# Transposed x for twelve of sixteen pairs: read from a second input layout

### What does this kernel compute?

```python
# x: (4, 4096, 2048) f32
state  = einsum('blh,hr->blr', x, Ws)            # Ws, Wa: (2048, 256)
action = einsum('blh,hr->blr', x, Wa)
q_values = einsum('bir,bjr->bij', state, action) / 16
weights  = softmax(where(causal, q_values, -inf))
out = einsum('bij,bjh->bih', weights, x)
x = layernorm(x + out @ Wo.T + bo)
# then the gated network with a Hadamard transform of its 8192 hidden values:
hidden = fwht(silu(x @ W1.T) * (x @ W3.T))
x = layernorm(x + hidden @ W2.T)
```

### What was edited?

Pairs 0 to 3 are transposed on TensorE as before. For pairs 4 to 15 the host hands over x a second time in transposed layout (`xt`), and the kernel loads it into `xT` directly, now four buffers instead of two; each load waits until the projection that last used its buffer is done. The rows of these pairs for the sums are loaded later, between and behind the transposed loads, and the sums wait for them. Two of the `xT` buffers lie in the pages of the last four `V` tiles, so these are loaded when all projections are done; the ninth block of sums is therefore the one of pair 11 and not of pair 15, and the loads of `Wo` follow the new order. The wait for the state eviction moves from the first to the third product of a projection.

```diff
-ORD = list(range(8)) + list(range(15, 7, -1))
+ORD = list(range(8)) + [11, 15, 14, 13, 12, 10, 9, 8]
+KX = 4
...
+FIRST = [min(q for q in range(16) if c < NCK[q]) for c in range(32)]
...
             for i in (2 * q + 3, 2 * q + 4):
-                if i < 16:
+                if i < KX:
                     x[i] = u
                     u += 4
...
     d_x = nc.dram_tensor("xo", [L, D], F32, kind="ExternalInput").ap()
+    d_xt = nc.dram_tensor("xt", [16 - KX, 128, 16, 256], F32, kind="ExternalInput").ap()
...
-        xT = [at(f"xT{i}", [128, 16, 256], BF16, page(41 + 3 * i)) for i in range(2)]
+        xT = [at(f"xT{i}", [128, 16, 256], BF16, page((41, 44, 28, 30)[i])) for i in range(4)]
...
-        l_x = [sem(f"l_x{c}") for c in range(32)]
+        l_x = [sem(f"l_x{c}") for c in range(2 * KX)]
+        l_xp = [sem(f"l_xp{i}") for i in range(16 - KX)]
+        l_xt = [[sem(f"l_xt{i}_{h}") for h in range(2)] for i in range(4)]
...
             def project(i):
                 for h in range(4):
-                    if 0 < i < 15:
+                    if 0 < i < KX - 1:
                         x_transposes(i + 1, h)
-                    if h == 0:
+                    if h == 0 and i < KX:
                         evicted(t, TR_X[i] + 2)
                         evicted(t, TR_X[i] + 3)
-                        if i > 0:
-                            t.wait_ge(ac_v, i)
-                            t.wait_ge(st_a, i)
+                    if h == 0 and i > 0:
+                        t.wait_ge(ac_v, i)
+                    if h == 2 and i > 0:
+                        t.wait_ge(st_a, i)
                     if i == 0 and h == 2:
                         t.wait_ge(l_ws, 16)
                     m = h % 2
                     for k in range(16):
                         if i == 0 and h == 0 and k % 8 == 0:
                             t.wait_ge(l_wa[k // 8], 16)
+                        if i >= KX and h == 0 and k % 8 == 0:
+                            t.wait_ge(l_xt[i % 4][k // 8], 16 * ((i - KX) // 4 + 1))
                         if h < 2:
-                            mm = t.matmul(pja[:, m, :], wa_bf[:, k, m * 128:(m + 1) * 128], xT[i % 2][:, k, :],
+                            mm = t.matmul(pja[:, m, :], wa_bf[:, k, m * 128:(m + 1) * 128], xT[i % 4][:, k, :],
                                           start=(k == 0), stop=(k == 15), skip_group_check=True)
                         else:
                             mm = t.matmul(pjs[:, m, 0:128], ws_bf[:, k, m * 128:(m + 1) * 128],
-                                          xT[i % 2][:, k, 0:128],
+                                          xT[i % 4][:, k, 0:128],
                                           start=(k == 0), stop=(k == 15), skip_group_check=True)
                     if m == 1:
                         mm.then_inc(pj_mm, 1)
...
                         for c in range(8 * g, min(8 * g + 8, NCK[q])):
+                            if n == 0 and c % 2 == 0 and c >= 2 * KX and FIRST[c] == q:
+                                t.wait_ge(l_xp[c // 2 - KX], 32)
                             mm = t.matmul(av[n % 2][:], PT[:, PT0[q] + c, :], V[c][:, n * 512:(n + 1) * 512],
                                           start=(c == 0), stop=(c == NCK[q] - 1), skip_group_check=True)
...
             def x_evict(i, h):
                 u = TR_X[i] + h
                 if u % 2 == 0:
-                    if i >= 2:
-                        v.wait_ge(pj_mm, 2 * (i - 1))
                     v.wait_ge(tr_mm, u + 1)
-                    v.tensor_copy(xT[i % 2][:, 8 * (h % 2):8 * (h % 2) + 8, (h // 2) * 128:(h // 2 + 1) * 128],
+                    v.tensor_copy(xT[i % 4][:, 8 * (h % 2):8 * (h % 2) + 8, (h // 2) * 128:(h // 2 + 1) * 128],
                                   tr[0][:]).then_inc(tr_v, 1)
...
                 for h in range(4):
-                    if i < 15:
+                    if i < KX - 1:
                         x_evict(i + 1, h)
                     if h == 2 and i > 0:
                         ac_evict(i)
...
             def project(i):
-                if 0 < i < 15:
+                if 0 < i < KX - 1:
                     for h in range(4):
                         x_evict(i + 1, h)
...
-            for c in range(2, 32):
+            for c in range(2, 2 * KX):
                 x_load(c)
+
+            def xt_load(i):
+                g.wait_ge(pj_mm, 2 * (i - 3))
+                for h in range(2):
+                    g.dma_start(out=xT[i % 4][:, 8 * h:8 * h + 8, :],
+                                in_=d_xt[i - KX, :, 8 * h:8 * h + 8, :]).then_inc(l_xt[i % 4][h], 16)
+
+            def pair_load(i):
+                for c in (2 * i, 2 * i + 1):
+                    g.dma_start(out=V[c][:], in_=d_x[c * 128:(c + 1) * 128, :]).then_inc(l_xp[i - KX], 16)
+
+            for i in range(4, 8):
+                xt_load(i)
+            for i in range(8, 12, 2):
+                pair_load(i // 2)
+                xt_load(i)
+                xt_load(i + 1)
+            for i in range(12, 16):
+                pair_load(i - 6)
+                xt_load(i)
+            for i in range(10, 14):
+                pair_load(i)
             g.dma_start(out=h128_bf[:], in_=d_h128).then_inc(l_h128, 16)
...
             g.wait_ge(pj_mm, 32)
+            pair_load(14)
+            pair_load(15)
             residual_load(0)
             wot_load(14)
             wot_load(15)
-            for q in range(8, 15):
+            for q in range(9, 15):
                 g.wait_ge(av_mm, 4 * q + 4)
-                wot_load(2 * (q - 8))
-                wot_load(2 * (q - 8) + 1)
+                for i in range(max(ORD[q:]), max(ORD[q + 1:]), -1):
+                    wot_load(2 * (15 - i))
+                    wot_load(2 * (15 - i) + 1)
...
+        xp = np.ascontiguousarray(xp)
         in_maps.append({
-            "xo": np.ascontiguousarray(xp).reshape(L, D),
+            "xo": xp.reshape(L, D),
+            "xt": np.ascontiguousarray(xp.reshape(16, 256, 16, 128)[KX:].transpose(0, 3, 2, 1)),
```

More of the change, by code:

```diff
@@ L677, in x_evict @@
                 if u % 2 == 1:
-                    if i >= 2:
-                        a.wait_ge(pj_mm, 2 * (i - 1))
                     a.wait_ge(tr_mm, u + 1)
-                    a.activation(xT[i % 2][:, 8 * (h % 2):8 * (h % 2) + 8, (h // 2) * 128:(h // 2 + 1) * 128],
+                    a.activation(xT[i % 4][:, 8 * (h % 2):8 * (h % 2) + 8, (h // 2) * 128:(h // 2 + 1) * 128],
                                  tr[1][:], AF.Copy).then_inc(tr_a, 1)
             def project(i):
-                if 0 < i < 15:
+                if 0 < i < KX - 1:
                     for h in range(4):
```

### Where does the old version spend its time?

How to read it: one execution, slowest core, us unless ns; L and a number is a source line. 1 busy time by engine, 2 the same in 40 slices (tenths; PEclk the granted TensorE clock), 3 DMA queues, 4 the chain that set the end, 5 groups by cost and what they waited for, 6 DMA issues and landing times.

```text
span 3440.7 us, 41986 instructions; the slowest of 8 cores (3428.6 to 3440.7 us)
## 1 busy us (share of the span) xinstructions
PE 3356.7 (98%) x16890; PEld 1605.4 (47%) x17120; DVE 1457.4 (42%) x1428; ACT 517.7 (15%) x779; POOL 113.3 (3%) x218
## 2 busy tenths in 40 slices
PE   7999999999999999999999999999999999999997
PEld 6754444444444444444444444444444444444443
DVE  2343437737777777777777776001001101210112
ACT  2432222211111111111111111100000000000001
POOL 2000000000000000000000000000000000000000
PEclk9999999999999999999999999999999999999998
DMA  9411346444444444444444444373134224762235
GB/s 161 88 46 42 73 147 204 164 123 100 127 128 128 128 128 129 127 129 127 129 127 128 128 127 109 71 212 79 43 132 138 74 84 152 265 197 78 82 111 182
DMA packets 158765, 425.50 MB, mean 124 GB/s; under 512 B 8432, under 2 KB 82288, under 8 KB 141936
## 3 DMA queue, kind: packets, MB, share of 16 engines
q1 hardware_dynamic: 125456, 276.97, 23.6%
q0 software_dynamic: 30816, 129.05, 20.0%
q10 hardware_dynamic: 2304, 16.78, 1.3%
HBM read 408.16 MB, written 109.05 MB: 150 GB/s over the span
## 4 chain that ended last, share of the span: by engine, by line
PE 96%; DMA 2%; issue 1%; ACT 1%; DVE 1%; POOL 0%; ACTq 0%; DVEq 0%; SPq 0%; POOLq 0%
PE up L412 26%; PE up L421 26%; PE dps L445 25%; PE av L331 6%; PE sc L355 3%; PE av L355 3%; PE pja L278 2%; PE tps L394 2%; DMA V<-xo 1%; PE sc L299 1%; PE tr L257 1%; PE pjs L281 1%; DMA w2h<-w2p 1%; PE tr L365 0%; PE tr L319 0%
## 5 line engine op out<-in xcount | busy, mean ns | idle before, releaser
L412 PE MATMUL up<-y1t,w1b 128*128 128x512 bf16 x4012 | 921.1, 379 | 6.1 <-ACT y1t L749 1.5
L421 PE MATMUL up<-y1t,w3b 128*128 128x512 bf16 x4011 | 920.9, 379 | 4.5
L445 PE MATMUL dps<-w2h,hgrp 128*128 128x512 bf16 x4096 | 886.8, 380 | 5.0 <-DMA w2h<-w2p 5.0
L445 PEld LDWEIGHTS dps<-w2h,hgrp 128*128 128x128 bf16 x4096 | 401.4, 98 | 490.3 <-issue 8.7
L412 PEld LDWEIGHTS up<-y1t,w1b 128*128 128x128 bf16 x4096 | 400.6, 98 | 484.7 <-issue 1.9
L421 PEld LDWEIGHTS up<-y1t,w3b 128*128 128x128 bf16 x4096 | 400.8, 98 | 483.2
L638 DVE TENSOR_TENSOR hst<-silu,up 128x512 bf16<-128x512 bf16 x256 | 176.1, 688 | 799.6 <-PE up L421 796.7
L653 DVE TENSOR_TENSOR z<-dps,z 128x512 f32<-128x512 f32 x64 | 44.2, 691 | 779.9 <-PE dps L445 779.9
L786 ACT ACTIVATE silu<-up 128x512 bf16<-128x512 f32 x256 | 152.8, 597 | 1126.5 <-PE up L412 1126.5
L331 PE MATMUL av<-V,PT 128*128 128x512 bf16 x1057 | 244.7, 379 | 16.1 <-DVE PT L515 7.8
L625 DVE TENSOR_TENSOR ty<-tx 128x2048 f32<-128x2048 f32 x96 | 219.4, 2285 | 0.0
(11 more groups left out here) (78 smaller groups left out, 1302.7 us busy)
## 6 DMA issues: line engine op xcount, KB each, us to landing
w2h<-w2p SPq DMA_DIRECT2D x72, 1024.0 KB, 5.2
tx<-w2c SPq DMA_DIRECT2D x32, 2048.0 KB, 12.7
w1b<-w1tp POOLq DMA_DIRECT2D x64, 512.0 KB, 7.5
w3b<-w3tp POOLq DMA_DIRECT2D x64, 512.0 KB, 8.6
hid<-hst SPq DMA_DIRECT2D x64, 512.0 KB, 8.9
w2p<-tw SPq DMA_DIRECT2D x32, 1024.0 KB, 13.1
hgrp<-hid SPq DMA_DIRECT2D x32, 1024.0 KB, 11.6
V<-xo POOLq DMA_DIRECT2D x32, 512.0 KB, 59.3
```

Of the source, the lines that this page charges most:

```text
L412: mm = t.matmul(up[n % 2][:], w1b[hc % 3][:, k * 128:(k + 1) * 128], y1t[:, k, n * 512:(n + 1) * 512], start=(k == 0), stop=(k == 15), ski ...
L421: mm = t.matmul(up[2 + n % 2][:], w3b[hc % 3][:, k * 128:(k + 1) * 128], y1t[:, k, n * 512:(n + 1) * 512], start=(k == 0), stop=(k == 15), ...
L445: mm = t.matmul(dps[m][:], hgrp[2 * qb + h2 // 4][:, h2 % 4, m * 128:(m + 1) * 128], w2h[s % 3][:, :, h2, :], start=(qb == 0 and h2 == 0), ...
```

### What were the times without the change?

| | us |
|---|---|
| time, median of 3 (3439.73 to 3441.69) | 3440.29 |
| profiled execution, its own time | 3442.28 |
| its span, slowest core (cores: 3428.6 to 3440.7) | 3440.7 |
| TensorE matmul busy (PE) | 3356.7 (98%) |
| VectorE busy (DVE) | 1457.4 (42%) |
| ScalarE busy (ACT) | 517.7 (15%) |
| x transposes on TensorE, 512 of 128x128, first and last start | 9.8 to 195.7 |
| issues of the 32 x loads, first and last | 2.2 to 32.7 |

### What happened to the run time?

Run time went down by 0.68%.

| | before | after |
|---|---|---|
| time, median of 7 runs, us | 3441.69 | 3419.9 |
| ratio to before (95% interval) | | 0.9932 (0.992 to 0.9944) |
| HBM read, MB | 408.16 | 433.32 |
| weight loads of TensorE (one for each matmul or transpose) | 17120 | 16736 |

The ratio amounts to 23.4 us (19.3 to 27.5), 0.68% faster; 3416 us had been forecast.

A forecast was written before the change was run, and what follows sets the result against it. TensorE was taken to set the pace where the change acts. Gains of 21.4 us for transposes, about 1.5 us for the state wait and perhaps 1.5 us at the ninth block summed to 24.4 us: 3416 us, range 3411 to 3423 us.

The forecast's parts named there:

- The time TensorE spends on the transposes is the gain: Projections of pairs 4 to 15 on TensorE: 12 pairs x 4 groups x 0.445 us removed, 21.4 us gained.
- Everything behind moves up: TensorE stays busy behind the projections, so all of the 24.4 us lies on the path that sets the end.
- The state eviction's wait: First product of a projection: the wait, 2.2 us in all, nearly vanishes when moved to the third; about 1.5 us gained.
- The ninth block of sums: Six score blocks to squeeze in, not eight: perhaps 1.5 us less waiting for VectorE's score copies and the longer exponential.
- The sum: Whole kernel: the transposes' time, the state eviction's wait and the ninth block of sums together gain 24.4 us.
- main term: TensorE's time for the removed transposes in the projections of 12 pairs, 21.4 us.
- two small terms: State eviction's wait in the projections and waits around the ninth block of sums, about 1.5 us each.
- Loads hidden: 12 transposed loads, 6 us a pair: first lands about 51 us, needed about 62; later ones 10 to 25 us ahead.
- The strongest way to the other side: Transposed loads at half rate, 12 us each: last lands about 225 us, wanted near 173; kernel about 3468 us; slower 0.03.

### Why was the prediction right?

**The time TensorE spends on the transposes is the gain: right, and shown.** The step was that a group of eight transposes takes 0.445 us of an engine that sets the pace, so that 48 groups fewer are 21.4 us. With nothing but the 384 transposes put back into the changed kernel (no evictions, loads and order as changed) the projections took 21.34 us longer, and the time returned to that of the kernel before (ratio 1.0006, 0.9979 to 1.0032). The main cause of the 23.4 us is therefore TensorE's own time for the removed transposes. The Trainium skill, "TensorE: Matmul & The Clock Gate", in the section "Wait — 56ns, not 53.3ns?", gives 55.6 ns from start to start for back-to-back matmuls of 128 columns at the full clock; this case agrees, with 21.34 us / 384 = 55.6 ns. A transpose's own duration in the trace, 219 ns, would have overstated the gain fourfold.

**Everything behind moves up: right.** The output projection starts 24.6 us earlier, counted from the first block of scores, and the kernel ends 23.4 us earlier; the difference was not followed.

**The state eviction's wait, taken as 1.5 us: the right wait at too low a price.** The forecast took the greater part of the 2.2 us that TensorE sits idle for it, but the wait costs more than its idle time. In the kernel before, each second projection of a couple starts 72.28 - 71.43 = 0.85 us after the start of the group of transposes ahead of it instead of 0.45 us, 0.40 us later for 0.24 us of idle time; for the seven waits this comes to an estimated 3.3 us. With the state wait moved and the transposes kept, 2.17 us were gained by the seventh block of sums, and four of the second projections still started 0.64 us behind that group. With no evictions of transposed x either, all started 0.45 us behind it, and 157.07 - 154.18 = 2.9 us were gained.

**The ninth block of sums, taken as 1.5 us: wrong as a net term.** The step was that six score blocks instead of eight have to be squeezed in ahead of it, so that waits for VectorE's score copies and for the exponential shrink. The mechanism is there: from the seventh to the ninth block the kernel gains 3.8 us, mainly as two of the four waits for score copies (1.7 us), 0.9 us of the wait behind the exponential and two score blocks (0.9 us) fall away. But blocks nine to sixteen give 3.1 us back up to the output projection, its own wait for a load left aside, and 0.6 us remain. The two score blocks only move into the ninth block, 0.9 us, and bring a wait for a score copy with them. It costs 0.45 us: in the kernel after the starts lie 228.85 - 227.97 = 0.88 us apart there, where score blocks in a row lie 0.43 us apart.

```profile
227.97 0.59 PE L307 MATMUL sc<-ac,st 128*128 128x512 bf16 x2
228.85 0.59 PE L307 MATMUL sc<-ac,st 128*128 128x512 bf16 x2 [0.29 <-DVE Praw L506]
```

The greatest part, 1.8 us, comes from the alternation of the evicting engines. The block of pair 11 has three transpose groups where that of pair 15 had four. The first group of weights of most blocks behind it is then evicted by ScalarE, in 1.02 us, and no longer by VectorE, in 0.69 us; six later blocks instead of two wait 0.95 us rather than 0.50 us. The prediction read the gain at the place of the edit and did not follow it into the blocks behind.

**The sum: close in part by luck.** Its main term was right to 0.1 us. The two small terms were 3.0 us together and came to 2.9 + 0.6 = 3.5 us at the output projection, one too small and the other too large.

**Loads hidden: right, but at the end with far less margin than claimed.** The forecast had the first transposed pair landing about 11 us ahead of need and the later ones 10 to 25 us. Ten of the twelve pairs did land 10 to 16 us before their projection started; pair 13 came 6.1 us before it and pair 15, the last, 2.4 us. The last two half loads of the kernel after (issues of 131 to 132.1 us, with the median time to landing), then the spread of all 24, then the projection that needs the last two on TensorE's timeline:

```profile
xT<-xt POOLq DMA_DIRECT2D x2, 512.0 KB, 37.1
```

```profile
DMA to landing us min/median/max: 6.9/19.4/38.9
```

```profile
172.98 3.66 PE L286 MATMUL pja<-xT,wa_bf 128*128 128x256 bf16 x32
```

Issued at 131.2 and 131.7 us, the later one lands at 131.7 + 38.9 = 170.6 us, and its projection starts at 172.98 us: 2.4 us to spare. The step that failed is the account of what shares the DMA engines. The forecast counted 18 pairs up to the last landing, 12 transposed and 6 for the sums, of 6 us each behind 45 us, which is 153 us (its 225 us for loads at half the rate comes from the same count). It left out the five stores of summed rows up to then, 512 KB each, by their bytes an estimated 15 us at 175 GB/s, which makes 168 us; no run left the stores out, so their share stays an estimate. The rate itself was nearly right: from 50 to 85 us of the kernel before, where nothing is stored, the loads moved 5.94 MB as stored, 170 GB/s, and twice that, 339 GB/s, as read, since f32 is read and bf16 stored (HBM reads grew by 433.32 - 408.16 = 25.2 MB, while 12.6 MB more were loaded into the tiles). The Trainium skill, "HBM Reference", "Specifications (TRN2)", states about 358 GB/s as the share of a core when both cores of a pair stream. The trace agrees to 5%, with 339 GB/s.

**The strongest way to the other side: a real danger, priced too low.** It was that the transposed loads run at half the rate, so that the last lands at 225 us where TensorE wants it near 173 us, with 52 us of waits and 3468 us in all. With every transposed load doubled, 12 us a pair instead of 6 us, the kernel took 3485.72 us, and the last transposed load landed at 239.9 us, 15 us later than priced, as much as five stores take by the same estimate, which were missing from this sum too. That the waits came to 52.9 us is chance: TensorE's work between them took 16 us longer, most of it at a lower granted clock, and the waits were shorter by about as much. It did not come to that in the kernel after. With the loads left out it took 3417.36 us and needed the same 132.84 us up to the seventh block: as built, the loads cost TensorE nothing that could be measured.

### What carries over to other kernels?

Where TensorE sets the pace, count a removed instruction by the distance between starts, not by its duration, and check on the timeline that the next instruction of the engine really moves up. Work moved from an engine to a queue is free until the queue is full: add up all that shares the queue, stores included, to the last landing. Here 2.4 us of margin were left, and twelve more pairs on the queue cost 69.2 us, nearly 6 us each. Where groups of work alternate between two engines of unequal speed, a change in the number of groups in one block shifts who serves the head of the blocks behind it.

### What did the runs show of the hardware?

TensorE's granted clock fell behind long waits. With the transposed loads doubled, TensorE stood still for 4 to 8 us at a time in most of its waits for them, and its granted clock fell (columns as in the windows above):

```profile
75.00:100.00 25.00, 17.56 (x157) 13.07 (x154) 4.56 (x11) 5.09 (x11) 3.25 (x7) 0.80 1.04 175
...
175.00:200.00 25.00, 12.41 (x96) 8.25 (x95) 2.67 (x7) 4.06 (x7) 1.06 (x2) 0.80 1.04 175
225.00:250.00 25.00, 12.14 (x108) 8.95 (x107) 1.70 (x5) 1.81 (x5) 4.13 (x8) 0.73 1.04 165
```

Behind a wait of 5.50 us 24 products of 256 columns took 5.28 us, 220 ns each; in the kernel after 32 of them take 65.75 - 62.26 = 3.49 us, 109 ns each. These are the two levels of the clock, 1.2 and 2.4 GHz. Behind a wait of 1.08 us 24 products took 2.78 us, 116 ns each: the clock had stayed at the upper level. The lower level cost this kernel little, about 2.2 us, because TensorE was waiting for loads all the way and the slow work lay between two landings.

A wait of TensorE costs more than its idle time: 0.40 us for 0.24 us of idle time, in the rows of the kernel before. And the two engines that empty its banks differ in speed: 128x1024 bf16 took VectorE 0.69 us and ScalarE 1.02 us.
